# Splitting the context on GpSimd and making K and V from f16 products in a cross-attention block

## The diff under test

GpSimd multiplies the K and V weights by 64 once and splits them into f16 high and low parts. The contexts of batches 0 and 1 are still loaded and used in f32. From batch 2 on, a context is loaded into the single buffer `ctx_in`, GpSimd splits it into `ctx_pair` (two f16 halves in the place of the f32 buffer; six instructions per batch, after the queries in its list), K and V are three f16 products each, accumulated in PSUM, and ScalarE's two copies out of PSUM scale by 1/64. SyncE issues the load of the context of batch k+4 at the end of unit k, after a wait for the split of batch k+3.

```diff
@@ -45,6 +45,7 @@
 EPS = 1e-5
 HALF = TOK // 2
 W_SCALE = 64.0
+WHOLE = 2
 TILES = [range(0, 4), range(4, TT)]
 HR = 6
 READY = (B - 2) * S // P
@@ -109,7 +110,10 @@
         any_row = sb("any_row", [P, S], F16)
         any_key = sb("any_key", [P, 2, S], F16)
         mask_add = sb("mask_add", [P, HK], F16)
-        ctxT = sb("ctxT", [P, NB, NK])
+        ctx_in = sb("ctx_in", [P, NK])
+        ctx_pair = sb("ctx_pair", [P, NB, 2, NK], F16)
+        w_scaled = sb("w_scaled", [P, 2, D])
+        w_pair = sb("w_pair", [P, 2, 2, D], F16)
         k_raw = sb("k_raw", [P, NK])
         zero = sb("zero", [P, 1])
         k_hi = sb("k_hi", [P, NK], F16)
@@ -145,7 +149,8 @@
         xn = attn[:, 0, :].rearrange("p (t d) -> p t d", d=D)
         acc = attn[:, 1, :].rearrange("p (t d) -> p t d", d=D)
         q_raw = attn[:, 1, :]
-        lnT = xnT = ctxT[:, NB - 1, 0:TOK]
+        ctx_whole = [ctx_pair[:, u, :, :].rearrange("p x k -> p (x k)").bitcast(F32) for u in range(NB)]
+        lnT = xnT = ctx_whole[NB - 1][:, 0:TOK]
         q_hi, q_lo = [probs[:, x, 0:TOK // 2].bitcast(F16) for x in range(2)]
         score = sb("score", [P, TT, E])
         topv = sb("topv", [P, 2, TT])
@@ -175,7 +180,7 @@
         first_k = [ring[:, 0, :], ring[:, 1, :], pv[:, :]]
 
         names = """
+        ctx_in_loaded ctx_hi_done ctx_split w_scaled w_hi_done w_split
...
         ln_stats ln_var ln_done ln_turned ln_copied q_made q_scaled q_hi_done q_split zero_set query_ones_set
         queries_placed later_queries_placed v_padded v_cleared warmed bias_folded bias_added
         mask_abs_done any_row_done any_spread any_done mask_ready qrs_made
@@ -190,7 +195,7 @@
         """.split()
         s = {n: sem("s_" + n) for n in names}
 
-        ctx_loaded = [sem(f"s_ctx_loaded{u}") for u in range(NB)]
+        ctx_loaded = [sem(f"s_ctx_loaded{u}") for u in range(WHOLE)]
         mask_placed = [sem(f"s_mask_placed{u}") for u in range(NB)]
         keys_placed = [sem(f"s_keys_placed{u}") for u in range(NB)]
         first_placed = [sem(f"s_first_placed{c}") for c in range(NCH)]
@@ -259,8 +264,12 @@
 
         def sp_load_ctx(sp, k, u):
 
-            sp.dma_start(ctxT[:, u, :], d["ctx"][bass.ds(k, 1), :, :].rearrange("b d k -> d (b k)"))\
-                .then_inc(ctx_loaded[u], 16)
+            if k < WHOLE:
+                sp.dma_start(ctx_whole[u], d["ctx"][bass.ds(k, 1), :, :].rearrange("b d k -> d (b k)"))\
+                    .then_inc(ctx_loaded[u], 16)
+            else:
+                sp.dma_start(ctx_in[:, :], d["ctx"][bass.ds(k, 1), :, :].rearrange("b d k -> d (b k)"))\
+                    .then_inc(s["ctx_in_loaded"], 16)
 
         def sp_load_mask(sp, k):
 
@@ -284,9 +293,6 @@
 
         def sp_unit(sp, b):
             k, u, t = b
-            if has(k, 3) and not known(k, 0):
-                sp.wait_ge(s["v_made"], NCH * (k + 1))
-                sp_load_ctx(sp, k + 3, u)
             if has(k, 2):
                 w = buf(b, 2)
                 if not known(k, 0):
@@ -300,6 +306,9 @@
                 for r in range(0 if known(k, -1) else 4):
                     sp.dma_start(keys[r:MROW:4, w, :, :], (k_lo if r % 2 else k_hi)[:, :])\
                         .then_inc(keys_placed[w], 16)
+            if has(k, 4) and not known(k, -1):
+                sp.wait_ge(s["ctx_split"], NCH * (k + 2))
+                sp_load_ctx(sp, k + 4, None)
 
 
         def pe_k(pe, b, c):
@@ -307,15 +316,25 @@
             k, u, t = b
             w = buf(b, 2)
             if c == 0:
-                pe.wait_ge(ctx_loaded[w], 16 * (lap(b, 2) + 1))
+                if k + 2 < WHOLE:
+                    pe.wait_ge(ctx_loaded[w], 16)
+                elif k + 2 == WHOLE:
+                    pe.wait_ge(s["w_split"], 1)
                 if has(k, -2):
                     pe.wait_ge(s["recip_done"], k - 1)
                 elif not known(k, 0):
                     pe.wait_ge(s["v_stored"], NCH * (k + 1))
             elif not known(k, -1):
                 pe.wait_ge(s["k_raw_stored"], NCH * (k + 1) + c)
-            nc.tensor.matmul((first_k[c] if known(k, -1) else misc)[:, 0:width(c)], w_qkv[:, 1, :], ctxT[:, w, chunk(c)],
-                             start=True, stop=True).then_inc(s["k_made"], 1)
+            out = (first_k[c] if known(k, -1) else misc)[:, 0:width(c)]
+            if k + 2 < WHOLE:
+                nc.tensor.matmul(out, w_qkv[:, 1, :], ctx_whole[w][:, chunk(c)],
+                                 start=True, stop=True).then_inc(s["k_made"], 1)
+                return
+            pe.wait_ge(s["ctx_split"], NCH * (k + 2 - WHOLE) + c + 1)
+            for i, (m, x) in enumerate(((0, 0), (0, 1), (1, 0))):
+                mm = nc.tensor.matmul(out, w_pair[:, 0, m, :], ctx_pair[:, w, x, chunk(c)], start=(i == 0), stop=(i == 2))
+            mm.then_inc(s["k_made"], 1)
 
         def pe_any(pe, b):
 
@@ -352,8 +371,13 @@
             for i in range(2 * half, 2 * half + 2):
                 j = 4 * c + i
                 m = tile_keys(j)
-                mm = nc.tensor.matmul(misc[0:m, i * P:(i + 1) * P], ctxT[:, buf(b, 1), j * P:j * P + m],
-                                      w_qkv[:, 2, :], start=True, stop=True)
+                out, at = misc[0:m, i * P:(i + 1) * P], slice(j * P, j * P + m)
+                if k + 1 < WHOLE:
+                    mm = nc.tensor.matmul(out, ctx_whole[buf(b, 1)][:, at], w_qkv[:, 2, :], start=True, stop=True)
+                    continue
+                for n, (x, y) in enumerate(((0, 0), (0, 1), (1, 0))):
+                    mm = nc.tensor.matmul(out, ctx_pair[:, buf(b, 1), x, at], w_pair[:, 1, y, :],
+                                          start=(n == 0), stop=(n == 2))
             if half:
                 mm.then_inc(s["v_made"], 1)
 
@@ -496,8 +520,8 @@
             act.wait_ge(s["k_made"], NCH * (k + 2) + c + 1)
             if not known(k, 0):
                 act.wait_ge(s["k_lo_made"], NCH * (k + 1) + c + 1)
-            nc.scalar.activation(k_raw[:, chunk(c)], misc[:, 0:width(c)], ACT.Identity,
-                                 bias=k_bias).then_inc(s["k_raw_stored"], 1)
+            nc.scalar.activation(k_raw[:, chunk(c)], misc[:, 0:width(c)], ACT.Identity, bias=k_bias,
+                                 scale=1.0 if k + 2 < WHOLE else 1 / W_SCALE).then_inc(s["k_raw_stored"], 1)
 
         def act_v(act, b, c):
 
@@ -508,9 +532,10 @@
             src = misc[:, :].rearrange("p (i h w) -> p i h w", i=4, w=DH)
             dst = v_ext[:, buf(b, 1), 4 * c:4 * c + 4, 0:H * VW].rearrange("p i (h w) -> p i h w", w=VW)
             full = 4 if c < NCH - 1 else 3
-            op = nc.scalar.activation(dst[:, 0:full, :, 1:VW], src[:, 0:full, :, :], ACT.Copy)
+            scale = 1.0 if k + 1 < WHOLE else 1 / W_SCALE
+            op = nc.scalar.activation(dst[:, 0:full, :, 1:VW], src[:, 0:full, :, :], ACT.Copy, scale=scale)
             if c == NCH - 1:
-                op = nc.scalar.activation(dst[0:KLAST, 3, :, 1:VW], src[0:KLAST, 3, :, :], ACT.Copy)
+                op = nc.scalar.activation(dst[0:KLAST, 3, :, 1:VW], src[0:KLAST, 3, :, :], ACT.Copy, scale=scale)
             op.then_inc(s["v_stored"], 1)
 
         def act_max_row(act, b):
@@ -689,6 +714,34 @@
             nc.gpsimd.tensor_tensor(k_lo[:, chunk(c)], k_raw[:, chunk(c)], k_hi[:, chunk(c)],
                                     ALU.subtract).then_inc(s["k_lo_made"], 1)
 
+        def pool_ctx(pool, b, c):
+
+            k, u, t = b
+            n = NCH * (k + 3 - WHOLE) + c
+            if c == 0:
+                pool.wait_ge(s["ctx_in_loaded"], 16 * (k + 4 - WHOLE))
+                if k < 0:
+                    pool.wait_ge(s["q_made"], 2)
+                else:
+                    pool.wait_ge(s["v_made"], NCH * (k + 1))
+            nc.gpsimd.tensor_tensor(ctx_pair[:, u, 0, chunk(c)], ctx_in[:, chunk(c)],
+                                    zero[:, :].to_broadcast([P, width(c)]), ALU.add).then_inc(s["ctx_hi_done"], 1)
+            pool.wait_ge(s["ctx_hi_done"], n + 1)
+            nc.gpsimd.tensor_tensor(ctx_pair[:, u, 1, chunk(c)], ctx_in[:, chunk(c)], ctx_pair[:, u, 0, chunk(c)],
+                                    ALU.subtract).then_inc(s["ctx_split"], 1)
+
+        def pool_weights(pool):
+
+            pool.wait_ge(s["qkv_loaded"], 32)
+            nc.gpsimd.tensor_scalar(w_scaled[:, :, :], w_qkv[:, 1:3, :], W_SCALE, None, ALU.mult)\
+                .then_inc(s["w_scaled"], 1)
+            pool.wait_ge(s["w_scaled"], 1)
+            nc.gpsimd.tensor_tensor(w_pair[:, :, 0, :], w_scaled[:, :, :], zero[:, :].unsqueeze(2).to_broadcast([P, 2, D]),
+                                    ALU.add).then_inc(s["w_hi_done"], 1)
+            pool.wait_ge(s["w_hi_done"], 1)
+            nc.gpsimd.tensor_tensor(w_pair[:, :, 1, :], w_scaled[:, :, :], w_pair[:, :, 0, :],
+                                    ALU.subtract).then_inc(s["w_split"], 1)
+
         def pool_queries(pool, b):
 
             k, u, t = b
@@ -715,6 +768,9 @@
```

(4 more changed lines are left out.)

2 lines of the change are left out of this document (1 added, 1 removed).

## The computation

```python
q = layernorm(x) @ qw.T + qb
k = ctx @ kw.T + kb
v = ctx @ vw.T + vb
scores = where(mask == 0, -1e9, (q * DH ** -0.5) . k)       # per batch and head: 56 x 1500
x = x + tanh(g_xattn) * ((softmax(scores) @ v) @ ow.T + ob)
...
x = x + tanh(g_ffn) * ffn(layernorm(x))                     # 8 routed experts (top 2) and a shared one
```

## Baseline

| | |
|---|---|
| median of 3 runs | 517.49 us (517.35 to 517.85) |
| span of the profiled execution, first to last instruction | 514.7 us; its time as a run is not listed |
| TensorE busy | 474.9 us, 92% |
| VectorE busy | 405.2 us, 79% |
| ScalarE busy | 344.8 us, 67% |
| GpSimd busy | 160.6 us, 31% |
| DMA moved | 72.74 MB |

### One profiled run, no edit

One profiled execution on the slowest core, in us unless ns is written; L12 is line 12 of the kernel. 1 busy time (PEld: TensorE's weight loads), 2 busy tenths in 40 slices (PEclk: granted clock), 3 DMA queues, 4 the chain that ended last, 5 costly groups with the idle time before them and its releaser, 6 DMA issues.

```text
span 514.7 us, 15741 instructions
## 1 busy us (share of the span) xinstructions
PE 474.9 (92%) x6779; PEld 352.4 (68%) x6779; DVE 405.2 (79%) x785; ACT 344.8 (67%) x429; POOL 160.6 (31%) x142
## 2 busy tenths in 40 slices
PE   2487999999999999999999999999999989999993
PEld 1133777687867777686777778686778857777772
DVE  5987777878878877878877877888686768888776
ACT  3764676767676576757666666767655878778872
POOL 4160524426061523426061533516295000000000
PEclk9778999999999999999999999999999999999998
DMA  7588869997797969697797979777400201131001
GB/s 207 159 217 202 172 162 204 253 223 157 180 198 164 209 163 206 173 215 157 177 198 172 207 165 208 171 148 153 91 3 3 84 2 30 54 83 42 3 2 36
DMA packets 40344, 72.74 MB, mean 141 GB/s; under 512 B 4306, under 2 KB 27475, under 8 KB 40276
## 3 DMA queue, kind: packets, MB, share of 16 engines
q1 hardware_dynamic: 39490, 70.81, 61.3%
q10 hardware_dynamic: 786, 0.94, 0.8%
HBM read 24.28 MB, written 0.46 MB: 48 GB/s over the span
## 4 chain that ended last, share of the span: by engine, by line
PE 79%; DVE 13%; ACT 4%; issue 3%; DMA 1%; DVEq 0%
PE ring L384 17%; PE pv L424 16%; PE st L405 11%; PE ring L355 9%; PE st L930 7%; PE ring L317 6%; PE ring L983 6%; DVE max_part L607 4%; ACT v_ext L511 2%; PE pv L983 2%; PE ring L392 1%; PE ring L338 1%; DVE sums L629 1%; DMA x_tok<-in_x 1%; DVE own_pv L625 1%
## 5 line engine op out<-in xcount | busy, mean ns | idle before, releaser
L607 DVE TENSOR_REDUCE max_part<-ring 112x1 f32<-112x512 f32 (+1 forms) x384 | 245.1, 676 | 72.3 <-PE ring L384 72.2
L531 ACT ACTIVATE probs<-st 128x896 f32<-128x896 f32 x192 | 172.5, 916 | 74.2 <-PE st L405 72.1
L384 PE MATMUL ring<-keys,qrs 121*112 121x512 f16 (+1 forms) x384 | 150.9, 395 | 11.4 <-ACT keys L536 4.5
L405 PEld LDWEIGHTS st<-qrs,keys 121*128 121x128 f16 (+1 forms) x1536 | 97.6, 102 | 29.8 <-issue 9.2
L405 PE MATMUL st<-qrs,keys 121*128 121x112 f16 (+1 forms) x1536 | 107.1, 213 | 1.0 <-ACT qrs L520 1.0
L424 PE MATMUL pv<-probs,v_ext 128*32 128x168 f32 (+3 forms) x3072 | 94.0, 262 | 0.2
L424 PEld LDWEIGHTS pv<-probs,v_ext 128*32 128x32 f32 (+1 forms) x3072 | 73.4, 109 | 21.9 <-issue 11.6
L384 PEld LDWEIGHTS ring<-keys,qrs 121*112 121x112 f16 x384 | 50.1, 131 | 46.8 <-issue 22.0
L686 POOL TENSOR_TENSOR k_hi<-k_raw,zero 128x512 f16<-128x512 f32 (+1 forms) x45 | 45.8, 1018 | 85.2 <-ACT k_raw L499 85.0
L355 PE MATMUL ring<-w_qkv,ctxT 128*128 128x128 f32 (+1 forms) x384 | 60.0, 278 | 1.6 <-ACT v_ext L511 0.5
L355 PEld LDWEIGHTS ring<-w_qkv,ctxT 128*128 128x128 f32 (+1 forms) x384 | 56.3, 188 | 6.4 <-ACT v_ext L511 4.4
(11 more groups left out here) (130 smaller groups left out, 367.6 us busy)
## 6 DMA issues: line engine op xcount, KB each, us to landing
keys<-mask_add SPq DMA_DIRECT2D x28, 750.0 KB, 8.8
ctxT<-in_ctx SPq DMA_DIRECT2D x16, 750.0 KB, 6.1
keys<-k_hi SPq DMA_DIRECT2D x30, 375.0 KB, 6.4
keys<-k_lo SPq DMA_DIRECT2D x30, 375.0 KB, 7.4
mask_raw<-in_mask SPq DMA_DIRECT2D x14, 375.0 KB, 3.7
up_w<-in_up_w SPq DMA_DIRECT2D x9, 256.0 KB, 2.9
down_w<-in_down_w SPq DMA_DIRECT2D x9, 256.0 KB, 3.3
keys<-keys SPq DMA_DIRECT2D x8, 128.0 KB, 2.5
```

The lines of the kernel that those rows point to most:

```text
L384: nc.tensor.matmul(ring[0:QW, m % 2, 0:width(c)], qrs[0:ROWS, w, p, :, :].rearrange("r h q -> r (h q)"), keys[0:ROWS, w, p, chunk(c)], sta ...
L405: mm = nc.tensor.matmul(st[0:m, j % 2, p // 4, QW * (p % 4):QW * (p % 4 + 1)], keys[0:ROWS, u, p, j * P:j * P + m], qrs[0:ROWS, u, p, :, : ...
L531: nc.scalar.activation(probs[0:m, j % 4, :].rearrange("p (h c) -> p h c", h=2), st[0:m, j % 2, :, 0:HQ // 2], ACT.Exp).then_inc(s["exps_do ...
L607: nc.vector.tensor_reduce(max_part[:, p, c:c + 1], ring[0:QW, m % 2, 0:width(c)], AX.X, ALU.max).then_inc(s["max_read"], 1)
```

## Measured

The edit saved 1.6% of the run time.

The changed kernel takes 509.31 us, median of 4 runs (506.63 to 510.53), against 517.42 (517.02 to 517.85) for the kernel before on the same chip. The ratio is 0.9842, with a 95% interval of 0.9814 to 0.987. It is faster by 8.1 us where 11.2 were forecast, and inside the range of 502.0 to 511.0. The profiled execution took 506.63 us, the shortest of the four, with a span of 504.8 us where the prediction put 503.5.

The account below looks back on a forecast made before the run. TensorE, busy for 92% of the span, was taken as the bound. Savings of 9.8 us (units 1 to 13), 0.5 (unit 14) and 0.9 (unit 0) sum to 11.2: 517.5 - 11.2 = 506.3 us, range 502.0 to 511.0.

Parts of the forecast that it names:

- K chunk 1 alone counts: TensorE's three K chunks per unit: each about 0.21 us shorter, but only the middle one's saving shortens the unit, by 0.21.
- TensorE's whole saving counts: Rival: TensorE's waits yield too, so all 1.17 us per unit become time, 500.8 us; chance 0.09.
- the gates: Three TensorE waits per unit: score 0 and V's second chunk for ScalarE's copies, score 7 for VectorE; they limit the gain.
- V: 0.09 per half step: Product with V on TensorE: six f16 products take 0.36 us in place of 0.45, over six half steps 0.54 per unit.
- VectorE as the pace: Rival: VectorE's 0.66 us per score read paces the V steps, leaving 0.35 per unit, 511.7 us; chance 0.10.
- a pace that eats the gain: Rival: V's weight load and product pairs run some 6 ns above 75 ns a product, 517 us, no change; chance 0.04.
- weight loads are not hidden: Rival: each V product waits for its own 98 ns weight load, +0.63 us per unit, 525.6 us; chance 0.05.
- Unit 0: 0.9: Unit 0 makes only batch 2's K from the split context, V stays f32: 1.0 us saved, of which 0.9 is counted.
- Unit 14: 0.5: Unit 14 makes only V from the split context, saving 0.5 us.
- GpSimd free, SyncE's load early enough: GpSimd's added 6.7 us per batch costs nothing, with 4.9 us slack before the next K; the moved context load arrives in time.
- VectorE's idle time before the maxima: A sign to look for: VectorE's waiting before its maxima falls by about 10 us in all.
- 13 x 0.75: Units 1 to 13 make both K and V from the split context, each 0.75 us shorter, 9.8 us in all.

Follow-up runs that it names:

- Experiment 3: The changed kernel with K from two f16 products per chunk, without low weights times high context: 512.1 us, ratio 0.9891.
- experiment 4: The changed kernel with V from two f16 products per tile in place of three: 506.84 us, ratio 0.9821.
- the two kernels with few masks: The changed kernel and the kernel before, each with the mask placed only once per buffer and reused by later batches: 505.05 and 516.5 us.
- experiment 7: The changed kernel without GpSimd's split from batch 5 on, later batches using the halves in their buffer: 509.74 us, ratio 0.9861.
- the kernel with few masks: The changed kernel with the mask placed only once per buffer, later batches reusing it: 505.05 us, ratio 0.9757.
- the later normalisation: The changed kernel with VectorE's normalisation one read later, behind the maximum of score 5: 507.68 us, ratio 0.9807.

## Afterwards

### Why the prediction was right, and what it missed

**The sign and the mechanism** were right, and the size of the plain gain too. Step by step:

- *K chunk 1 alone counts.* The chunk shrank by 0.22 (0.21 forecast). Product by product against the kernel before, TensorE's stream in unit 9 is 0.21 us earlier after chunk 1, 0.41 after chunk 2, and 0.21 again at score 7. Experiment 3 took one product from each chunk, and one of three counted. The rival "TensorE's whole saving counts" (500.8 us) is out: the gates held, and their waits are in the rows of unit 9.
- *V: 0.09 per half step.* It measured 0.11 (0.45 to 0.34). Of 6 x 0.11 = 0.66 some 0.07 went to gates: the unit lost 0.81 in all, 0.22 from K and 0.59 from V. The forecast was 0.75, though its own terms, 0.21 + 0.54 - 0.05, make 0.70: the 0.05 for the gates was named and then not taken off, which brought the term nearer to what came. *VectorE as the pace* (511.7 us) did not decide this change, but it is next: experiment 4 got half of what it took away.
- *The pace of the f16 pairs*: six go in 0.34 us, 56 ns each. The 81 ns that the Trainium skill (TensorE: Matmul & The Clock Gate, "Back-to-back issue gap") gives is not what this shape shows. The weight loads, 102 ns each at L379 in the page after, are hidden, so the rivals "a pace that eats the gain" and "weight loads are not hidden" are out.
- *Unit 0: 0.9.* Between the two kernels with few masks it is 24.75 - 23.74 = 1.0. One pair of traces doesn't settle it, since this unit alone varies by over 1 us: the kernel before had 25.93 in its own profile, and kernels with the same unit 0 as the changed one took 23.7 to 25.0.
- *Unit 14: 0.5.* It went from 24.28 to 23.69, by 0.6.
- *GpSimd free, SyncE's load early enough*: the split ended 5.3 us before the next K (4.9 forecast), and experiment 7 took it away for nothing.
- *VectorE's idle time before the maxima*: from 72.2 to 66.0 us for all forms, 6 in place of some 10. The stills give it time back.
- *What lies around the span.* I added 2.8 us, as the median of before stood above the profiled span. In single runs time and span lie 1.8 us apart (506.63 and 504.8). If that holds for the kernel before too, its profiled execution was itself about 1 us faster than its median. One span isn't the span of the median. The span fell by 9.9 us, to 504.8 and not 503.5: units 1 to 13 gave 7.5 us (9.8 forecast), unit 0 gave 2.1 and unit 14 0.6, and the rest of the program took 0.3 us longer.
- *The clock row* was misread: its slices below 90% are three near the start and the last one, none further on the earlier trace rows. Nothing in the sum hung on it.

**The step that failed** is the one that isn't in the sum: that units 1 to 13 repeat unit 9, "13 x 0.75". Five of them stand up to 1.4 us above it, since TensorE arrives at the end of an instruction block before the next one is there. The kernel before does not quite repeat unit 9 either: in its profile one such still shows, of 0.34 us, in unit 5, whose 0.47 above its neighbours I passed over. So the forecast of 506.3 was 3.0 us low; the kernel with few masks, 505.05, is 2.9 and 4.3 us below the change's two medians, and that is the gap. That the range held is in part luck: the room in it had been made for other cases, for gates that yield and for VectorE's pace.

**What stays open.** The trace shows when an instruction transfer begins and how long its packet takes (0.9 to 1.4 us in units 1 to 13), and that it begins later when masks are placed, but not when it was asked for, nor what it queues behind; that it stands behind the placements' descriptors is a reading that fits and isn't seen by itself. Why context loads don't disturb it and placements do, wasn't settled. Smaller placements, or placements issued from another queue, weren't tried, nor a shift that would put the slow stretch into the FFN. No version that computes all beats the change clearly: the later normalisation has the lowest median (507.68), against the change's own two (507.99 and 509.31).

### What to carry to other kernels

When a bounding engine issues hundreds of instructions per unit, count them: its instructions are fetched too, and a change that adds instructions and shortens the unit cuts into the time that each fetch has. Look at the lengths of *all* units and not of one; idle time put down to "issue" inside a run of equal instructions, at a fixed spacing in the engine's list, is the sign. To measure what an edit itself is worth, compare units without stills: 0.22 us per unit were exact there, where the medians showed no gain.

### What the runs showed of the hardware

- TensorE stood still for 0.3 to 3.5 us at single instructions 193 or 194 of a block of 256 of its list, the same ones in each run of a program, with lengths that vary from run to run. With the masks placed once per buffer there were none in units 1 to 13 of the kernel before and none in units 1 to 12 of the changed one, whose unit 13 was 0.15 us longer.
- In units 1 to 13 of all kernels run here, TensorE never passed such a border between 1.1 and 2.3 us after the start of the newest instruction transfer. In the changed kernel 10 of 38 stood at 2.5 to 3.1.
- The next instruction transfer began a median 2.5 us after TensorE passed a border in the changed kernel, 2.0 without the context loads, and 0.7 without the mask placements.
- Two placements of 750 KB within SBUF, issued together, had both landed after a median 11.0 us; issued one after the other, beside other transfers, after 18.0 us.
